# The block's end is moved ahead of the last tile, without GpSimd's drain, and VectorE waits for the store

## What was changed

The block ends after the trunk's products, and it is opened with `no_gpsimd_drain=True`. The last tile's products, VectorE's close and the store follow it as plain code of their engines. The wait for `out_stored` is the last instruction of VectorE, where it was SyncE's. The helpers `make_mask`, `product` and `weights_of` are moved up unchanged.

```diff
-        def end_store(sp):
-            sp.wait_ge(out_stored, 16)
-
-        with nc.Block() as block:
-
-            @block.sync
-            def _(sp):
-                sp.wait_ge(close_done, CLOSE_STEPS)
-                sp.dma_start(out, y[:, :]).then_inc(out_stored, 16)
+        with nc.Block(no_gpsimd_drain=True) as block:
...
             @block.vector
...
-                (last_mask, add_parts and the close, from dve.wait_ge(acc_done, 1) on)
             @block.tensor
...
                 last.then_inc(acc_done, 1)
-                (the last tile's products)
-
-        end_store(nc.sync)
+
+        def close(dve):
+            (the same lines: sums of the trunk, last_mask, close)
+            dve.wait_ge(out_stored, 16)
+
+        def last_products(pe):
+            (the same lines)
+
+        def store(sp):
+            sp.wait_ge(close_done, CLOSE_STEPS)
+            sp.dma_start(out, y[:, :]).then_inc(out_stored, 16)
+
+        last_products(nc.tensor)
+        close(nc.vector)
+        store(nc.sync)
```

More of the change, by code:

```diff
@@ L124, in build, with make_mask, product, weights_of @@
         load_plain(nc.sync)
-        def end_store(sp):
-            sp.wait_ge(out_stored, 16)
-        with nc.Block() as block:
-            @block.sync
-            def _(sp):
-                sp.wait_ge(close_done, CLOSE_STEPS)
-                sp.dma_start(out, y[:, :]).then_inc(out_stored, 16)
+        def make_mask(dst, src):
+            return nc.vector.tensor_scalar(dst, src, 0.0, None, ALU.is_gt)
+        def product(j, mask, weights, start=False, stop=False):
+            return nc.tensor.matmul(acc[:, j, 0:PARTS * COLS], mask, weights,
+                                    start=start, stop=stop, skip_group_check=True)
+        def weights_of(chunk):
+            return wq_parts[:, bass.ds(chunk, 1), :, :].rearrange("p c t f -> p (c t f)")
+        with nc.Block(no_gpsimd_drain=True) as block:
             @block.gpsimd
@@ L183, in _ @@
                 nc.vector.tensor_tensor(part(2), wq_rest[:, :, :], part(1), ALU.subtract).then_inc(prep_done, 1)
-                def make_mask(dst, src):
-                    return nc.vector.tensor_scalar(dst, src, 0.0, None, ALU.is_gt)
                 make_mask(masks_all[:, :], x_plain[:, LEFT_AT:X_AT + QUAD * BATCH]).then_inc(mask_ready, RING)
@@ L228, in _ @@
                         k += pairs
[L230 to L261, removed]
             @block.tensor
             def _(pe):
[L265 to L270, removed]
                 pe.wait_ge(prep_done, PREP_STEPS)
@@ L298, in _, with last_mask, add_parts @@
                 last.then_inc(acc_done, 1)
[L300 to L307, removed]
-        end_store(nc.sync)
+        def close(dve):
+            def last_mask(n):
+                c, k = sum(LAST_LOADS[:n]), LAST_LOADS[n]
+                dve.wait_ge(last_loaded[n], 16)
+                make_mask(mask_last[:, c * P:(c + k) * P], x_last[:, c * P:(c + k) * P]).then_inc(last_ready, 1)
+            def add_parts(j, k):
+                return nc.vector.tensor_reduce(
+                    sums[:, j:j + k, :],
+                    acc[:, j:j + k, 0:PARTS * COLS].rearrange("p j (t f) -> p j f t", t=PARTS),
+                    AX_X, ALU.add)
+            dve.wait_ge(acc_done, 1)
+            add_parts(0, TRUNK_TILES).then_inc(close_done, 1)
+            dve.wait_ge(close_done, 1)
+            half = sums[:, 0:TRUNK_TILES, 0:FACTORS]
+            nc.vector.scalar_tensor_tensor(out=half, in0=half, scalar=0.5, in1=half, op0=ALU.mult,
+                                           op1=ALU.mult).then_inc(close_done, 1)
+            for n in range(len(LAST_LOADS)):
+                last_mask(n)
+            dve.wait_ge(close_done, 2)
+            nc.vector.tensor_reduce(y[:, 0:TRUNK_TILES], sums[:, 0:TRUNK_TILES, :], AX_X,
+                                    ALU.add).then_inc(close_done, 1)
+            dve.wait_ge(acc_done, 2)
+            add_parts(TRUNK_TILES, 1).then_inc(close_done, 1)
+            dve.wait_ge(close_done, 4)
+            last = sums[:, TRUNK_TILES, 0:FACTORS]
+            nc.vector.tensor_tensor_reduce(out=halves[:, :], in0=last, in1=last, scale=0.5,
+                                           scalar=sums[:, TRUNK_TILES, FACTORS:COLS], op0=ALU.mult, op1=ALU.add,
+                                           accum_out=y[:, TRUNK_TILES:TILES]).then_inc(close_done, 1)
+            dve.wait_ge(out_stored, 16)
@@ new lines, in last_products @@
+        def last_products(pe):
+            c = 0
+            for n, k in enumerate(LAST_LOADS):
+                pe.wait_ge(last_ready, n + 1)
+                for _ in range(k):
+                    last = product(TRUNK_TILES, mask_last[:, c * P:(c + 1) * P], weights_of(MAIN + c),
+                                   stop=c == TAIL - 1)
+                    c += 1
+            last.then_inc(acc_done, 1)
+        def store(sp):
+            sp.wait_ge(close_done, CLOSE_STEPS)
+            sp.dma_start(out, y[:, :]).then_inc(out_stored, 16)
```

## The program it belongs to

```python
# x0: 1024 x 12500 integers (0 or 1), W: 12500 x 16 float32
m = (x0 > 0).astype(W.dtype)
s = m @ W
q = m @ jnp.sum(W * W, axis=-1)
return 0.5 * (jnp.sum(s * s, axis=-1) - q)
```

## Where the time went without the edit

| | us |
|---|---|
| median of 3 runs | 127.5 |
| lowest to highest | 127.38 to 127.53 |
| the profiled execution | 127.43 |
| its span in the trace | 126.1 |
| TensorE busy | 39.3 |
| VectorE busy | 49.2 |
| GpSimd busy | 8.4 |

### Its profile

How to read it: one execution, slowest core, us unless ns; L and a number is a source line. 1 busy time by engine, 2 the same in 40 slices (tenths; PEclk the granted TensorE clock), 3 DMA queues, 4 the chain that set the end, 5 groups by cost and what they waited for, 6 DMA issues and landing times.

```text
span 126.1 us, 2052 instructions
## 1 busy us (share of the span) xinstructions
PE 39.3 (31%) x812; PEld 35.3 (28%) x812; DVE 49.2 (39%) x59; POOL 8.4 (7%) x17
## 2 busy tenths in 40 slices
PE   0000000150045982000871000684000595447543
PEld 0000000040044872000751000674000484446442
DVE  0005999800646670001680000862000765422553
POOL 0005300000000001000009500000000000000000
PEclk9999999999999999999999755555555555555555
DMA  4999995998977987997797798799779998999990
GB/s 131 442 475 426 405 333 187 312 281 218 333 166 166 312 187 166 197 301 166 166 333 166 166 322 177 166 208 291 166 166 239 218 218 189 215 215 208 209 200 3
DMA packets 2160, 29.78 MB, mean 236 GB/s; under 512 B 368, under 2 KB 752, under 8 KB 1136
## 3 DMA queue, kind: packets, MB, share of 16 engines
q0 software_dynamic: 1728, 22.28, 83.2%
q1 hardware_dynamic: 432, 7.50, 14.3%
HBM read 52.06 MB, written 0.00 MB: 413 GB/s over the span
## 4 chain that ended last, share of the span: by engine, by line
DMA 84%; DVE 5%; PE 5%; POOL 2%; issue 2%; another core or an unknown queue 1%; DVEq 0%
DMA x_plain<-x_dram 47%; DMA x_half<-x_dram 38%; PE acc L266 5%; DVE masks_all L186 3%; POOL x_half L148 1%; POOL x_plain L154 1%; DVE mask_last L186 1%; DVE sums L236 1%; DVE sums L246 0%; DVE halves L259 0%; DVEq L186 0%; DVEq L204 0%; DVEq L223 0%; DVEq L130 0%
## 5 line engine op out<-in xcount | busy, mean ns | idle before, releaser
L266 PE MATMUL acc<-wq_parts,masks_all 128*128 (+2 forms) x791 | 37.9, 219 | 83.2 <-DVE masks_all L186 82.9
L266 PEld LDWEIGHTS acc<-wq_parts,masks_all 128*128 128x128 bf16 (+2 forms) x791 | 34.2, 118 | 86.8 <-issue 86.6
L186 DVE TENSOR_SCALAR masks_all<-x_half 128x2048 bf16 x32 | 21.9, 694 | 44.2 <-DMA x_half<-x_dram 37.3
L186 DVE TENSOR_SCALAR masks_all<-x_plain 128x1792 bf16<-128x1792 bf16 (+4 forms) x11 | 13.3, 1217 | 17.6 <-DMA x_plain<-x_dram 12.9
L148 POOL DMA_DIRECT2D x_half<-x_dram x4 | 2.3, 568 | 62.4 <-DVE masks_all L186 51.9
L171 DVE SCALAR_TENSOR_TENSOR w_sq<-x_plain 128x1584 f32<-128x1584 f32 x1 | 1.8, 1809 | 10.7 <-DMA x_plain<-x_dram 10.7
L154 POOL DMA_DIRECT2D x_plain<-x_dram x5 | 2.7, 557 | 0.0
L183 DVE TENSOR_TENSOR wq_parts<-wq_rest,wq_parts 128x1683 bf16<-128x1683 f32 x1 | 1.9, 1918 | 0.0
L179 DVE TENSOR_TENSOR wq_rest<-wq,wq_parts 128x1683 f32<-128x1683 f32 x1 | 1.9, 1914 | 0.0
L177 DVE CAST wq_parts<-wq 128x1683 bf16<-128x1683 f32 x1 | 1.9, 1908 | 0.0
L181 DVE CAST wq_parts<-wq_rest 128x1683 bf16<-128x1683 f32 x1 | 1.9, 1906 | 0.0
(11 more groups left out here) (5 smaller groups left out, 0.5 us busy)
## 6 DMA issues: line engine op xcount, KB each, us to landing
x_half<-x_dram POOLq DMA_DIRECT2D x4, 4096.0 KB, 31.3
x_plain<-x_dram SPq DMA_DIRECT2D x1, 4096.0 KB, 31.2
x_plain<-x_dram SPq DMA_DIRECT2D x1, 3224.0 KB, 9.9
x_plain<-x_dram POOLq DMA_DIRECT2D x1, 1792.0 KB, 39.4
x_plain<-x_dram POOLq DMA_DIRECT2D x1, 1344.0 KB, 45.3
x_plain<-x_dram POOLq DMA_DIRECT2D x1, 896.0 KB, 49.1
x_plain<-x_dram POOLq DMA_DIRECT2D x1, 448.0 KB, 50.7
x_last<-x_dram POOLq DMA_DIRECT2D x1, 384.0 KB, 52.6
```

The costliest lines, as they stand in the source:

```text
L186: return nc.vector.tensor_scalar(dst, src, 0.0, None, ALU.is_gt)
L266: return nc.tensor.matmul(acc[:, j, 0:PARTS * COLS], mask, weights, start=start, stop=stop, skip_group_check=True)
```

## Forecast, written ahead of the run

The prediction took the kernel to be bound by its last transfers, then a short chain of small steps from trunk products to store. It summed 127.5 + 0.12 - 0.3 = 127.3 us, between 126.7 and 127.8.

## Measured

The edit hardly moved the run time (+0.13%).

| | before | changed |
|---|---|---|
| median, us | 127.52 | 127.66 |
| lowest to highest, us | 127.38 to 127.75 | 127.53 to 128.02 |
| runs | 22 | 22 |
| the profiled execution, us | 127.43 | 127.73 |
| its span in the trace, us | 126.11 | 126.27 |

The ratio is 1.0013, with a 95% interval of 1.0007 to 1.0019: the changed kernel is about 0.14 us slower.

A forecast was written before the change was run, and what follows sets the result against it.

The forecast's parts named there:

- the gap: Behind the span, 1.3 us follow; engines leaving before the store lands were to take off an estimated 0.3 us.
- The meeting was to add 0.2 us in front of the sums: Between the trunk's products and VectorE's sums: the engines' moved meeting delays the sums by 0.2 us, part of it hidden.
- 0.12 us were to stay on the path: At the last tile: of the meeting's 0.2 us, about 0.12 us stays, TensorE's first twelve products having under 0.1 us spare.
- the removal of GpSimd's drain: At the old meeting beside the store: taking out the 54 us drain was to be worth nothing inside the span.
- own way to a slower outcome: Meeting costs 0.4 us, fully delaying sums, mask and products; leaving costs the same from any engine: 127.9 us; slower given 0.22.

## Review

### Why the forecast of a small gain was wrong

The measured outcome, 127.66 us against 127.52, has one cause: VectorE instead of SyncE waits for the store and so is the last engine to finish. The gap, the execution less the span of its trace, is then 1.46 us instead of 1.33 (means of 22 and 27 runs). With the wait alone put back on SyncE, and the meeting left where the change puts it, the kernel took 127.53 us against 127.54 of the kernel before; with only the wait moved to VectorE and everything else as before, 127.68 us.

- **The step that failed, and with it the sign: the gap.** The forecast put all of the 1.3 us behind the span and took 0.3 off it, since the engines leave earlier and what they do when leaving falls under the store. Both were its author's estimate: it said itself that no row split the gap, and no run shows what the engines do when they leave. Instead the gap grew by 0.13 us. With the meeting early, so that TensorE, ScalarE and GpSimd are done before the store lands, and SyncE last, the gap was 1.32 us, as with the late meeting (1.33): leaving early brought nothing. What the gap does depend on is which engine waits for the store and finishes last: SyncE 1.33 and 1.32 us, VectorE 1.46, 1.47 and 1.43, ScalarE 1.49. The profiled executions, whose spans are known more finely, agree: 1.32 and 1.30 us with SyncE, 1.44 to 1.46 with VectorE, 1.50 with ScalarE.

- **The meeting was to add 0.2 us in front of the sums.** Its place was right, its size was not: the sums start 0.44 us behind the products instead of 0.04, so it added 0.40. The estimate came from the old meeting, where the last drain to end was SyncE's (125.1, 123 ns) and VectorE's EVENT_SEMAPHORE started at 125.3. In the new one it is TensorE's (120.8, 520 ns), which ends near 121.3, behind its last product at 121.26; the EVENT_SEMAPHOREs of TensorE, GpSimd and VectorE follow at 121.4, 121.5 and 121.6 and the sums at 121.70.

- **Of these, 0.12 us were to stay on the path, because only TensorE's first twelve products of the last tile come later and had under 0.1 us to spare.** Nothing stayed: from the end of the trunk's products to the last tile's sums it is 3.03 us against 3.04. Two spares were missed or made too small. First, the last tile's first mask had been held by its load, which landed near 122.0 (issued at 69.4, 52.6 us in flight), and started 0.92 us behind the trunk's products; with the meeting it started 1.19 us behind them. That is 0.27 us later, not 0.40. Second, TensorE took 1.46 us for the last tile's 21 products with a wait for the second mask in between, and 1.19 without it. These 0.27 us are just what was asked. The forecast had looked at that wait, behind the twelfth product, and put it at under 0.1 us; the weight loads alone were idle there for 0.22. How much longer a meeting could be hidden was not measured. With the drain left in the moved meeting the 21 products took 1.09 us, so 0.10 us more (1.19 less 1.09) is an estimate of what is left on TensorE's side.

- **Inside the span the removal of GpSimd's drain was to be worth nothing.** The mean spans of 126.23 and 126.21 us agree with it for the whole change; the removal by itself in the old place was not run. What it does do is keep the moved meeting short: with the drain left in it the sums started at 124.19 instead of 121.70 and the kernel took 130.3 us.

The time of 127.66 us lies inside the forecast's range of 126.7 to 127.8, but only because the range was wide: of the two terms of its sum, the one was to be 0.3 us less and was 0.13 more, the other was to be 0.12 and was nothing.

The forecast's own way to a slower outcome did not see the cause either. It gave the meeting the right 0.4 us, but let all of it reach the end, for 127.9 us, and held that leaving costs the same from any engine.

One trap lay in the comparison of the two traces. The profiled spans differ by 0.17 us (126.274 against 126.106), and the store went out 0.15 us later; a reader could take that for the meeting. But VectorE's first instruction already started 0.26 us later, behind a first load that took 10.2 us instead of 9.9, and the mean spans are alike (126.23 and 126.21 us).

What fills the gap the traces do not show, and so why it is smaller with SyncE (1.33 us against 1.46 and 1.49) stays open. GpSimd and TensorE as the last engine were not tried, nor a wait on SyncE and another engine at once, which would tell whether the wait is dear on the other engines or whether it costs that SyncE leaves before them. One candidate does not fit: a transfer of 0.01 MB on the instruction queue behind the store stands in the trace of the kernel before (gap 1.33 us) and of the one with only the wait moved (1.47), and not in those of the changed kernel (1.46) and of the one with the wait back on SyncE (1.32).

### What to carry to other kernels

Where a kernel ends on a wait for its store, it is worth trying which engine should hold that wait; here SyncE was the cheapest of three, and 0.13 to 0.16 us hung on it. An amount that no row shows, like the 0.3 us taken off the gap, should not carry the sign of a forecast. Subtract the span from the execution's time over many runs before explaining a small difference by the timeline: here the mean span stayed (126.21, 126.23 and 126.20 us) while the gap went from 1.33 to 1.46 and 1.47, and what the last two kernels share is the engine of the last wait. And a delay is charged to the path only after following it to the next thing that waits anyway: here a load that landed at 122.0 took up 0.13 us of the meeting's 0.40, and TensorE's wait for the second mask the other 0.27.

### What was not expected of the hardware

- The execution's time less the span of its trace differed with the engine that waits for the store: 1.33 us with SyncE (27 runs), 1.46 with VectorE (22 runs), 1.49 with ScalarE (11 runs).
- GpSimd's drain at the meeting ended about 0.5 us behind the landing of its last transfer: it took 54.3 us in the kernel before, to 124.0, where its last load landed near 123.5 (issued at 70.5, 53.0 us in flight); and 53.9 us, to 123.9, in the kernel with the moved meeting and the drain, where the last load landed near 123.4 (issued at 70.8, 52.6 us in flight). No run gave GpSimd earlier transfers, so that the drain waits for them is inferred from these ends.
- The meeting of the engines behind TensorE's products held VectorE for 0.40 us more than the plain wait on the products (0.44 us in the changed kernel and with the wait back on SyncE, against 0.04 in the kernel before).
